# Expert rows rounded to 64: whole tiles first, then steps of two half tiles side by side in the array

## What was changed

The routed rows of each expert are rounded up to 64 instead of 128. Nine whole tiles of 128 rows run first; then come eleven steps of two halves of 64 rows, each half with an expert of its own: 20 steps a layer in place of 23. In such a step the first half's rows take columns 0 to 63 of the array and the second's columns 64 to 127, with a matmul each; the first half's weights are the resident ones, and the second half's gate, up and down weights are fetched from device memory into one of two buffers. The rows of a half are loaded, numbered and looked up apart. VectorE makes a third list, of halves. The loops begin at other steps, and two steps that were in a loop are written out.

```diff
-SLOTS_T = (ROUTED - E) // P + E
+HALF = P // 2
+HALVES = (ROUTED - E) // HALF + E
+WHOLE_T = (ROUTED - E * (P - 1) + P - 1) // P
+PAIR_T = (HALVES - 2 * WHOLE_T + 1) // 2
+SLOTS_T = WHOLE_T + PAIR_T
...
+        second_up = [[R2[:, 4448:4448 + GU], xnT[:, :, :].rearrange("p k s -> p (k s)")[:, 0:GU]],
+                     [PTR[:, 0:GU], PTR[:, GU:2 * GU]]]
+        second_down = [[XN[:, 0:4 * D], XN[:, 4 * D:6 * D]],
+                       [vaug[:, :], xnT[:, :, :].rearrange("p k s -> p (k s)")[:, GU:GU + 2 * D]]]
...
+        def second_up_sync(l, i, n, p):
+
+            e = second_of(i)
+            if not (isinstance(i, int) and i < WHOLE_T + 2):
+                nc.sync.wait_ge(FF[l]["gu"], 4 * i - 4)
+            for kk in range(KD):
+                nc.sync.dma_start(second_up[p][kk], dr["wgu"][bass.ds(e, 1), kk * P:(kk + 1) * P, :].rearrange("o p n -> (o p) n")
+                                  ).then_inc(s_up[p], 16)
...
+        def pair_up(l, i, n, p, e):
+
+            s = FF[l]
+            nc.tensor.wait_ge(s["x_e"], i + 1)
+            nc.tensor.wait_ge(s["hid"], 2 * i)
+            nc.tensor.wait_ge(s_up[p], second_landed(l, n, p))
+            for half in range(2):
+                for gu in range(2):
+                    bk = BK[2 * half + gu]
+                    for kk in range(KD):
+                        o = gu * I + half * IH
+                        nc.tensor.matmul(bk[HALF:P, 0:IH], xsT[:, p, kk, HALF:P], second_up[p][kk][:, o:o + IH],
+                                         start=kk == 0, stop=kk == KD - 1, skip_group_check=True)
+                        last = nc.tensor.matmul(bk[0:HALF, 0:IH], xsT[:, p, kk, 0:HALF],
+                                                wgu[:, bass.ds(e * (KD * GU) + (kk * GU + o), IH)],
+                                                start=kk == 0, stop=kk == KD - 1, skip_group_check=True)
+                    last.then_inc(s["gu"], 1)
+
+        def pair_down(l, i, n, p, e):
...
+            for c in range(6):
+                w = second_down[p][c // 4][0:CH[c], (c % 4) * D:(c % 4 + 1) * D]
+                nc.tensor.matmul(BK[7][HALF:P, 0:D], hT[0:CH[c], p, c, HALF:P], w,
+                                 start=c == 0, stop=c == 5, skip_group_check=True)
+                last = nc.tensor.matmul(BK[7][0:HALF, 0:D], hT[0:CH[c], p, c, 0:HALF],
+                                        wd[0:CH[c], bass.ds(e * (6 * D) + c * D, D)],
+                                        start=c == 0, stop=c == 5, skip_group_check=True)
+            last.then_inc(s["down"], 1)
...
-                tile_up(l, i, n, p, e)
-                tile_down(l, i - 1, n + p - 1, 1 - p, before)
...
+                (tile_up if whole(i) else pair_up)(l, i, n, p, e)
+                (tile_down if whole(i - 1) else pair_down)(l, i - 1, n + p - 1, 1 - p, before)
...
+            def step(i, n, p):
+
+                tile_sync(l, i + 1, n + p, 1 - p)
+                second_up_sync(l, i + 2, n + 1, p)
+                second_down_sync(l, i + 1, n + p, 1 - p)
```

More of the change, by code:

```diff
@@ L42 @@
 ROUTED = T * TOPK
-SLOTS_T = (ROUTED - E) // P + E
+HALF = P // 2
[3 more added lines that the diff above has]
+SLOTS_T = WHOLE_T + PAIR_T
 BEFORE = (B - 1) * S * TOPK
 FULL_T = (BEFORE - E * (P - 1) + P - 1) // P
-REST_T = SLOTS_T - FULL_T
-SLOTS = E * T + (SLOTS_T - ROUTED // P) * P
+LATE_T = WHOLE_T - FULL_T
+SLOTS = E * T + (2 * SLOTS_T - ROUTED // HALF) * HALF
 ROW = 128
@@ L83, in shape_constants @@
         np.repeat(e[:, None] + 1, E, 1).T.reshape(-1) * P,
+        np.arange(24, dtype=np.float32) * HALF,
     ]).astype(np.float32)
@@ L194, in build_hybrid @@
         onesb = wb[:, o:o + 64].bitcast(BF16); o += 64
-        small = wb[:, o:o + 264]; o += 264
+        small = wb[:, o:o + 288]; o += 288
         ids = wb[:, o:o + 15 + ROW].bitcast(I32); o += 15 + ROW
@@ L220, in build_hybrid @@
         o = 1672
-        eid = XN[0:1, o:o + 24].bitcast(I32); o += 24
-        row = XN[0:1, o:o + 24].bitcast(I32); o += 24
+        eid = XN[0:1, o:o + WHOLE_T + 2 * PAIR_T].bitcast(I32); o += WHOLE_T + 2 * PAIR_T
+        row = XN[0:1, o:o + WHOLE_T + 2 * PAIR_T].bitcast(I32); o += WHOLE_T + 2 * PAIR_T
         rows = XN[:, o:o + 2].bitcast(I32); o += 2
@@ L230, in passed @@
                     for k in range(2)]
-        early_lists, late_lists = passed(FULL_T, o), passed(REST_T, 1024)
-        assert o + 2 * FULL_T * (E + 1) <= 1896 and 1024 + 2 * REST_T * (E + 1) <= 1536
+        early_lists, late_lists, pair_lists = passed(FULL_T, o), passed(LATE_T, 1024), passed(2 * PAIR_T, 1024)
+        assert o + 2 * FULL_T * (E + 1) <= 1896 and 1024 + 4 * PAIR_T * (E + 1) <= 1536
+        more = XN[0:1, 896:896 + E]
+        passed_halves = XN[0:1, 768:768 + 2 * E * E].rearrange("p (e j) -> p e j", j=2 * E)
         FILLS = 8
@@ L285, in build_hybrid @@
         s_own = sem("s_own")
+        s_fetched = [sem(f"s_fetched{b}") for b in range(B)]
+        s_up = [sem("s_up0"), sem("s_up1")]
+        s_dn = [sem("s_dn0"), sem("s_dn1")]
         def named(prefix, names):
@@ L313, in build_hybrid @@
               "slot eid dlt exp1 scatter0 scatter1 xs0 xs1 x_t x_e gu silu hid hid_t hte_v hte_s "
-              "down y_e row0 row1 rows ys0 ys1 g0 g1 g2 g3 weights weighed first added")
+              "down y_e row0 row1 rows ys0 ys1 weights weighed first added")
         FF = {1: named("ff1", FN), 3: named("ff3", FN)}
@@ L1297, in slots_vector, with units_vector @@
             v.tensor_copy(slot.rearrange("p (k t) -> p k t", k=2)[:, :, 2 * b:2 * b + 2], slf).then_inc(s["slot"], 1)
-        def tiles_vector(l, at, n, buffers, first):
+        def units_vector(l, at, n, unit, have, buffers):
             s = FF[l]
@@ L1303, in tiles_vector @@
             ecm, ecb = buffers
[L1304 to L1313, removed]
+            steps = small[0:1, 176:176 + n] if unit == P else small[0:1, 264:264 + n]
+            link(v.tensor_tensor(cmp, have[:, None, :].broadcast_to([1, E + 1, E]),
                                  small[0:1, 80:152].rearrange("p (e j) -> p e j", j=E), ALU.mult))
@@ L1322, in tiles_vector, with whole_vector @@
             link(v.tensor_copy(eid[:, at:at + n], eidf[:, 0:n]),
-                 v.scalar_tensor_tensor(out=rowf[:, 0:n], in0=rowf[:, 0:n], scalar=float(P), in1=small[0:1, 176:176 + n],
+                 v.scalar_tensor_tensor(out=rowf[:, 0:n], in0=rowf[:, 0:n], scalar=float(unit), in1=steps,
                                         op0=ALU.mult, op1=ALU.add))
             v.tensor_copy(row[:, at:at + n], rowf[:, 0:n]).then_inc(s["eid"], 1)
+        def whole_vector():
+            v = nc.vector
+            c8 = cmp[:, 0:E, :]
+            link(v.tensor_tensor(c8, total[:, :, None].broadcast_to([1, E, 8]),
+                                 small[0:1, 200:264].rearrange("p (e j) -> p e j", e=E), ALU.is_ge))
+            link(v.tensor_reduce(ntl, c8, AX, ALU.add))
+            link(v.tensor_scalar(jump[:, 1:E + 1], ntl, -1.0, float(T // P), ALU.mult, ALU.add))
         def full_tiles_vector(l):
@@ L1331, in full_tiles_vector @@
             link(v.memset(jump[:, 0:1], 0.0))
-            tiles_vector(l, 0, FULL_T, early_lists, True)
+            whole_vector()
+            units_vector(l, 0, FULL_T, P, ntl, early_lists)
             link(v.tensor_scalar(over, base[:, 0:E], -1.0, float(FULL_T), ALU.mult, ALU.add))
@@ L1335, in full_tiles_vector, with late_tiles_vector, halves_vector @@
                  v.memset(jump[:, 0:1], 0.0))
+        def late_tiles_vector(l):
+            v = nc.vector
+            whole_vector()
+            link(v.tensor_tensor(left, ntl, taken, ALU.subtract),
+                 v.tensor_tensor(jump[:, 0:E], jump[:, 0:E], taken, ALU.add))
+            units_vector(l, FULL_T, LATE_T, P, left, late_lists)
+            link(v.tensor_scalar(over, base[:, 0:E], -1.0, float(LATE_T), ALU.mult, ALU.add))
+            link(v.scalar_tensor_tensor(out=more, in0=over, scalar=0.0, in1=left, op0=ALU.max, op1=ALU.min))
+            link(v.tensor_tensor(taken, taken, more, ALU.add))
+        def halves_vector(l):
+            v = nc.vector
+            link(v.tensor_tensor(passed_halves, total[:, :, None].broadcast_to([1, E, 2 * E]),
+                                 small[0:1, None, 264:264 + 2 * E].broadcast_to([1, E, 2 * E]), ALU.is_gt),
+                 v.memset(jump[:, 0:1], 0.0))
+            link(v.tensor_reduce(ntl, passed_halves, AX, ALU.add))
+            link(v.tensor_scalar(jump[:, 1:E + 1], ntl, -1.0, float(T // HALF), ALU.mult, ALU.add))
+            link(v.scalar_tensor_tensor(out=left, in0=taken, scalar=-2.0, in1=ntl, op0=ALU.mult, op1=ALU.add),
+                 v.scalar_tensor_tensor(out=jump[:, 0:E], in0=taken, scalar=2.0, in1=jump[:, 0:E],
+                                        op0=ALU.mult, op1=ALU.add))
+            units_vector(l, WHOLE_T, 2 * PAIR_T, HALF, left, pair_lists)
         def weights_vector(l):
@@ L1412, in finish_vector @@
             hidden_vector(l, 2, 1)
```

(133 more changed lines are left out.)

## What the kernel has to compute

```python
logits = xf @ router_w.T                      # 1024 rows, E = 8 experts
top_vals, top_idx = jax.lax.top_k(logits, 2)
top_w = jax.nn.softmax(top_vals, axis=-1)
for e in range(E):
    h = jax.nn.silu(xf @ Wg[e].T) * (xf @ Wu[e].T)   # 256 -> 688
    y = h @ Wd[e].T                                  # 688 -> 256
    out = out + combine[:, e:e + 1] * y
```

## Baseline

| what | value |
|---|---|
| time, median of 3 runs | 862.13 us (860.15 to 864.83) |
| span of the profiled execution | 871.1 us |
| PE busy | 749.8 us, 86% |
| PE weight load busy | 571.1 us, 66% |
| DVE busy | 370.1 us, 42% |
| ACT busy | 311.4 us, 36% |
| POOL busy | 249.6 us, 29% |
| DMA, mean over the span | 101 GB/s |
| chain that ended last, by engine | PE 76%, DVE 9%, DMA 4%, ACT 4% |
| the chain's first three lines | L1520 (up) 25%, L1547 (down) 14%, L1006 9% |
| loop of layer 1, 290 to 445 us | PE busy 149.93 of 155.00 us, granted clock 1.00 |
| loop of layer 3, 700 to 845 us | PE busy 144.89 of 145.00 us, granted clock 1.00 |

### One profiled run, no edit

The page is one execution under the profiler, slowest core; times in us unless marked ns, Lnnn a source line. Parts: engine busy times, 40 slices in busy tenths (PEclk is TensorE's granted clock), DMA queues, the critical chain, the costliest instruction groups (busy, mean ns, idle before and its releaser), DMA issues.

```text
span 871.1 us, 14389 instructions
## 1 busy us (share of the span) xinstructions
PE 749.8 (86%) x4676; PEld 571.1 (66%) x4677; DVE 370.1 (42%) x950; ACT 311.4 (36%) x634; POOL 249.6 (29%) x323
## 2 busy tenths in 40 slices
PE   5999999989489999999927589887869999999990
PEld 3777777777357677777725367665647777777760
DVE  4455465767424222212256777676443312222211
ACT  2114253355232443343222244444534343353321
POOL 2550412323214212211223323262651511112113
PEclk9997999899679999999977799999989999999995
DMA  7379971469551161112031632120410110110004
GB/s 194 68 244 340 279 155 24 104 230 315 163 141 61 37 220 54 36 36 78 19 109 29 197 88 47 36 71 2 167 55 20 61 43 24 36 36 29 26 19 151
DMA packets 48123, 88.07 MB, mean 101 GB/s; under 512 B 8913, under 2 KB 37329, under 8 KB 45937
## 3 DMA queue, kind: packets, MB, share of 16 engines
q1 hardware_dynamic: 36743, 54.56, 22.2%
q0 software_dynamic: 7568, 30.97, 9.7%
q10 hardware_dynamic: 3760, 1.87, 0.8%
HBM read 52.04 MB, written 35.03 MB: 100 GB/s over the span
## 4 chain that ended last, share of the span: by engine, by line
PE 76%; DVE 9%; DMA 4%; ACT 4%; issue 2%; POOL 2%; SPq 1%; ACTq 0%; POOLq 0%; DVEq 0%
PE bank L1520 25%; PE bank L1547 14%; PE bank L1006 9%; PE bank L474 5%; PE bank L1533 4%; PE bank L464 2%; PE bank L595 2%; PE bank L552 2%; DVE XN L615 2%; PE bank L459 1%; PE bank L516 1%; PE bank L569 1%; PE bank L1507 1%; PE bank L518 1%; PE bank L387 1%
## 5 line engine op out<-in xcount | busy, mean ns | idle before, releaser
L1520 PE MATMUL bank<-wgu,R 128*128 x736 | 225.0, 458 | 0.4 <-issue 0.4
L1520 PEld LDWEIGHTS bank<-wgu,R 128*128 128x128 f32 x736 | 137.6, 193 | 65.8 <-issue 3.6
L1547 PE MATMUL bank<-R 112*128 (+1 forms) x552 | 127.0, 379 | 1.4 <-ACT R L1569 1.4
L1585 DVE TENSOR_TENSOR R<-R,bank 128x344 f32<-128x344 f32 x92 | 47.2, 513 | 183.8 <-PE bank L1520 173.6
L1547 PEld LDWEIGHTS bank<-R 112*128 112x128 f32 (+1 forms) x552 | 104.4, 190 | 22.4 <-issue 1.9
L1496 POOL DMA_INDIRECT rows_out<-R,XN x46 | 45.6, 992 | 170.4 <-ACT R L1577 158.9
L1592 DVE COPY R<-bank 112x512 f32<-112x512 f32 x46 | 31.7, 690 | 103.8 <-PE bank L1533 103.8
L664 ACT ACTIVATE PTR<-bank 128x512 f32<-128x512 f32 x96 | 50.6, 598 | 55.9 <-PE bank L518 55.6
L1577 ACT ACTIVATE R<-bank 128x256 f32<-128x256 f32 x46 | 17.7, 385 | 146.9 <-PE bank L1547 146.9
L1563 ACT ACTIVATE R<-bank 128x344 f32<-128x344 f32 x92 | 41.9, 457 | 76.7 <-PE bank L1520 76.5
L1488 POOL DMA_DIRECT2D XN<-row_of_slot x46 | 26.1, 568 | 135.8 <-issue 133.2
(11 more groups left out here) (194 smaller groups left out, 1248.5 us busy)
## 6 DMA issues: line engine op xcount, KB each, us to landing
wgu<-in_wgu SPq DMA_DIRECT2D x10, 1376.0 KB, 12.0
slots_in<-wgu POOLq DMA_DIRECT2D x1, 9088.0 KB, 27.7
row_of_slot<-in_unused POOLq DMA_DIRECT2D x2, 4544.0 KB, 18.0
R<-slots_in SPq DMA_DIRECT2D x46, 128.0 KB, 2.0
wgu<-R SPq DMA_DIRECT2D x32, 128.0 KB, 2.4
R<-R SPq DMA_DIRECT2D x32, 128.0 KB, 2.4
R<-in_wd SPq DMA_DIRECT2D x8, 448.0 KB, 8.7
PTR<-rows_out SPq DMA_DIRECT2D x12, 256.0 KB, 4.1
```

The costliest lines, as they stand in the source:

```text
L1520: last = nc.tensor.matmul(BK[2 * half + gu][:, 0:IH], xsT[:, p, kk, :], wgu[:, bass.ds(e * (KD * GU) + (kk * GU + gu * I + half * IH), IH) ...
L1547: last = nc.tensor.matmul(down_bank(i)[:, 0:D], hT[0:CH[c], p, c, :], wd[0:CH[c], bass.ds(e * (6 * D) + c * D, D)], start=c == 0, stop=c == 5)
L1585: v.tensor_tensor(hh[:, half * IH:(half + 1) * IH], sg[:, half * IH:(half + 1) * IH], BK[2 * half + 1][:, 0:IH], ALU.mult).then_inc(s["hid ...
```

## A guess before measuring

TensorE was taken to set the pace of the expert stage: 862 - 48.6 (steps saved) + 13 (weight loads, width changes) + 4 (lists, first fetches) = 831 us, with a range of 808 to 872 us.

## On the chip

The edit saved 4.1% of the run time.

The kernel takes 827.11 us (median of 4 runs, 826.52 to 833.79), before 863.48 us beside it: a ratio of 0.9588, with a 95% interval of 0.954 to 0.9636. That is 36.4 us less.

The account below looks back on a forecast made before the run.

Parts of the forecast that it names:

- Three steps a layer are worth 48.6 us: Expert stage, two layers: 20 steps instead of 23 save 6 x 8.10 = 48.6 us if half-steps cost no more.
- Two halves stream at once: Up and down matmuls in half-steps: two column halves overlap, coming close to 2 times, argued from attention's 2.9 of 4.
- 0.6 us a step of halves for weight loads and changes of width, 13 us in all: Up and down in half-steps: 0.6 us allowed on 7.55 us, over 22 steps 13 us.
- 4 us for longer lists and late rows: VectorE's longer routing lists and first fetches delaying row loads behind them: 4 us in all.
- The fetch fits into a step: Second half's weights, 1376 + 688 KB a step: 6.3 us of transfer, under the 8.1 us step, with two buffers.
- The way to a slower kernel: Weight fetch sets the pace, holding half-steps at 11 us: 881 us total; chance of slower by over 0.5% put at 0.16.
- Vector, scalar and GpSimd work has slack in this stage: Expert stage: work on these engines has slack; the forecast gave no size for it.

## Afterwards

### Why the prediction was right, and which step of it failed

The time was forecast at 831 us and is 827.11. The main cause is the one named: TensorE is the pace of the mixtures, three steps a layer are gone (51.8 us for both layers), and a step of halves costs nearly the same as a whole one (8.38 us against 8.10), because the two column halves stream at the same time. A step is one round of TensorE's loop, from one up to the next. The step that failed is the slack put down for GpSimd, last in this list.

- *Three steps a layer are worth 48.6 us.* Shown, and a little more: with 20 whole steps and no transfers of weights the two mixtures took 340.8 us against 392.6 before, 51.8 us less. One wait of TensorE in each mixture, before the turning of hidden rows, also fell from 2.1 to 1.6 us; the rest of the 3 us was not traced. The durations with which the forecast filled the step (4.79 + 2.76 + 0.82 = 8.37 us) overlap; from start to start up takes 4.63 us, down 2.60 and the turnings 0.87, which are the 8.10.
- *Two halves stream at once.* Shown. The records start in pairs 0.01 us apart, a pair every 0.29 us, so 32 records take the time of 16: 1.98 of a possible 2, where the forecast had argued from 2.9 of a possible 4 in the attention. With the second half's matmuls put ahead of all of the first's, the same work took 913.69 us in all. The Trainium skill, "TensorEngine Tiling (Array Packing)", Theoretical Speedup, states up to 2 times for a dimension of at most 64; the trace agrees, with 16 pairs in 4.68 us where 16 whole-width records took 4.63.
- *0.6 us a step of halves for weight loads and changes of width, 13 us in all.* An allowance that no row of the kernel before gave; right in kind, too large: the step is 8.38 us against 8.10, and over the two mixtures the halves cost 8.5 us, 0.39 a step. The Trainium skill, "TensorEngine Tiling (Array Packing)", Key Properties, states that a change of tiling mode drains TensorE; the trace fits that, with 0.31 us across each change where 0.21 to 0.22 stood before.
- *4 us for longer lists and late rows.* An allowance without a row, too, and not found: TensorE's waits for rows are 0.8 and 1.0 us, one in each mixture, where before there was one of 0.6, and with 20 whole steps, the longer lists still in, the mixtures fell by more than six steps.
- *The fetch fits into a step.* Right for TensorE: the first mixture's loop of halves moved 251 GB/s with TensorE busy for 95.0 of 96.0 us, its waits in the mixtures show none for fetched weights, and with the transfers left out the two mixtures were 1.0 us shorter. The way to a slower kernel, a fetch that holds the step at 11 us, did not come.
- *Vector, scalar and GpSimd work has slack in this stage.* This step failed for GpSimd. With the fetch beside them its scatters take 5.3 us to land (median) in the first mixture's loop of halves, 2.5 without it. GpSimd loads a later tile's row numbers only after the scatter that uses the old ones has landed, so its round, from one scatter to the next, grew: from 331.87 to 411.26 us nine rounds took 8.8 us each (7.9 to 10.2), and the step is 8.38. A copy of 4352 KB that it issues at 305.40, shortly before this loop, had put it some 9 us behind, and it could no longer make that up; without the fetch the same copy put it behind too, and rounds of 5.6 to 7.3 us made it up by 347.10. The gather of the first mixture, which loads the scattered results back, started 8.9 us after the last down matmul instead of 3.6, which is 5.3 us later. With that copy issued later and all else equal it started 3.7 us after, and the kernel took 822.01 us. In the second mixture, which has no such copy, it started 3.7 us after with the fetch too. So it takes both, the slower landing and the copy.

The sum with what was measured: -51.8 for the steps, +8.5 for the halves, +1.0 for the fetch within the mixtures, +5.3 for the late gather: -37.0 us, where the timed runs show -36.4. That this sum is so near is in part luck: the whole stretch between the two mixtures grew by 3.2 us, not 5.3, and the difference is not explained. The nearness of the forecast is luck in part as well: its 13 + 4 us of costs against 14.8 us found came near in total since prices too high and a price left out nearly cancelled.

### What to carry to other kernels

Small tiles of two owners can share the array by column halves at almost the price of one, if the two owners' matmuls stand near each other in the program. A stream of transfers that fits the pace of the main engine still has to be priced for every engine that waits for its own small transfers beside it: take the round of that engine, put the slower landing into it, and compare it with the step, not the engine's busy share. A delay early in such a loop is harmless only while the round is shorter than the step.

### What the hardware showed that was not expected

- Matmuls of different column halves did not always start in program order. With all matmuls of one half ahead of the other's, down of the second half began at 355.58 us ahead of three up records of the first half (355.87, 356.16 and 356.45) that precede it in the program. The Trainium skill, "TensorE: Matmul & The Clock Gate", Part 3, The mechanism, states that matmuls start and end in program order; the starts in this trace do not agree, and the measurement decides. On ends nothing is said here, since the profile models them.
- The reach was short. With 16 records of one half ahead of 16 of the other, the other half's matmuls came in beside the 13th, four ahead. Grouped bank by bank, four records of one half and then four of the other, the overlap was complete (824.44 us); grouped by whole projections it was mostly lost (913.69 us).
- Scatters issued by GpSimd landed in 5.3 us instead of 2.5 us (medians) while weights streamed on another queue at a DMA share of 0.78. The Trainium skill, "DMA: Bandwidth & Descriptors", Queues, rings and completion order, states that a DMA engine takes turns between its queues packet by packet; the slower landing fits that, but no run here shows the turns themselves.
